# Perceiver block on one core: state-space prologue reordered, recurrent attention's own products formed chunk by chunk

## The chip, the cores and the metric

One core of a Trainium2 chip runs the whole program. Times are device microseconds of that core from start to end of one execution; lower is better. The kernel before took 1006.06 us as the median of three runs (1005.78 to 1008.32).

## What is computed

The input x is 64 sequences of 32 tokens with 128 features (2048 tokens), with a context of 257 tokens per sequence. Six blocks follow each other, each on the LayerNorm of x, and each result is added to x. Cut to what matters here:

```python
x = x + L0_xattn(ctx, ctx, ln(x))            # one head
x = x + L0_attn(ln(x))                       # selective state space, below
x = x + L0_ffn(ln(x))                        # ternary weights, int8 activations, depthwise convolution
x = x + L1_xattn(ln(x), ctx, ctx, mask)      # 16 heads
x = x + L1_attn(ln(x))                       # recurrent attention, below
x = x + L1_ffn(ln(x))                        # top-1 of 8 experts

# L0_attn
xz = x @ w_in.T + b_in
x_ssm, z = split(xz); z = silu(z)
dt = softplus(x_ssm @ w_dt.T + b_dt)
Bm, Cm = x_ssm @ w_B.T + b_B, x_ssm @ w_C.T + b_C
h = exp(A * dt) * h + dt * Bm * x_ssm        # for each of 16 states, scan over 32 tokens
y = (sum(h * Cm) + D * x_ssm) * z
out = layernorm(y @ w_out.T + b_out + x) * gamma + beta

# L0_ffn: weight_quant
scale = 1 / clip(mean(abs(w)), 1e-5)
wq = clip(round(w * scale), -1, 1) / scale

# L1_attn, per head h: state of 128 x 32
o_t = r_t @ (H + bonus * k_t v_t^T)          # "own product": r_t * bonus * k_t, summed, times v_t
H = H * exp(w_t) + k_t v_t^T
```

## The kernel before

The program is written out by hand: one function per stage and engine (`a_pe`, `b_dve`, ...), the stages A to F being the six blocks. Each engine runs its functions in order, A to F, and engines wait for each other on counting semaphores. So the order on an engine is the order of the code, and an instruction that waits holds everything behind it on its engine. SP issues nearly all DMAs, in order too. There are 16 tiles of 128 tokens, in four chunks of 512 (`NC`, index `c`).

A LayerNorm is spread over four engines: `ln_dve` makes statistics and variance per chunk (L216 to L223), `ln_pool` raises the variance to the power -1/2 (L247), the first chunks are normalised by ACT (`ln_half`, L239, `SPLIT` says how many), the rest by DVE (L230), `ln_pe` transposes (L263) and `ln_act` copies to `xnT` (L273).

**Stage A, cross-attention.** A software pipeline over 16 tiles (`pipeline`, L275), step t working on tiles t down to t-4; DVE's step is the row maximum (L466), the context sum (L474), the update of x (L481) and a reciprocal (L485). The last eight steps are written out behind the loop.

**Stage B, state space.** The prologue runs the LayerNorm over all chunks, with two input products per chunk on PE (`inputs`: x half L639, gate half L642), copied by ACT (L709, SiLU at L712). Then per chunk the time-step product (L648) and the B/C product (L652, 96 rows, three copies of 32), which DVE (L761) and ACT (L716, L719) take out of PSUM. B and C are kept in `b_part` as three bf16 parts that add up to the float: cast, subtract, cast, subtract, cast over all 2048 tokens on DVE (L769, L773). ACT makes the softplus (L724, L725), DVE adds and multiplies (L778, L779). Then 32 turns (16 states, two halves of the tokens): PE spreads B and C over all partitions (L671), DVE multiplies (`drive`, L786) and scans (L803), ACT makes the decay (L733) and copies C (L741), POOL multiplies (L632), PE sums over the states (L665). Between prologue and scan POOL adds two biases to the residual (L617, L620) and converts the mask (L626), which SP writes to DRAM for stage D (16 DMAs, L542), followed by the first context loads (L546).

**Stage C, quantised MLP.** DVE begins with the sums of the absolute weights (L864), which PE totals (L945), quantises both weights (L875 to L877), then LayerNorm and per chunk the activation scales, for which PE waits (L953). PE and ACT also make the keys and values of stage D in here, tile by tile (`keys_pe`, L578, L582; ACT L599, L602).

**Stage E, recurrent attention.** Twenty units (4 chunks, 5 mixes in the order w, r, g, v, k). Per unit PE makes the mix (`mixing`, L1493, L1496), DVE the mixed input in two instructions (L1679, L1682), PE the projections of it (`product`, L1473), which leave PSUM through six banks by ACT or DVE (L1673) in the order of the table `outs`. Behind the last unit DVE forms r * bonus * k for each head over all tokens (L1692), PE sums it with a vector of ones into 32 rows per head (L1546), DVE multiplies with v (L1696), ACT exponentiates the decays (L1635); then five levels of products follow (`jobs`: PE L1564, DVE L1704, L1713, L1719).

## Time and profile before

| what | value |
|---|---|
| median of three runs | 1006.06 us (1005.78 to 1008.32) |
| the profiled execution, its own time | 999.61 us |
| span of that execution | 997.7 us, 17409 instructions |
| busy, share of the span | PE 75%, DVE 64%, ACT 49%, POOL 41% |
| granted TensorE clock, mean | 0.886 of full speed |
| chain of waits, by engine | PE 26%, POOL 14%, issue 13%, DVE 12%, DMA 5%, ACT 5% |

The span runs from the first to the last instruction; the execution's own time also has what lies around it. All sums below are made against 999.61. The shares are averages over six stages with different limits, so the windows and the timeline of one stage are read for anything that is said of that stage. In the timeline a row is a start, a duration, an engine, a line, the operation, output and input, a count, and in brackets the idle time before with what ended it. The scan of stage B takes 117.5 to 236.5 us, stage C lasts to 393, stage D to 658, the projections of stage E 679 to 755, stage F begins at about 855.

### The profile page before, as it was taken

What the parts mean: (1) busy time and instruction counts of PE and PEld (TensorE: products, weight loads), DVE (VectorE), ACT (ScalarE), POOL (GpSimd) and SP (SyncE); (2) the same over time, 40 slices, a digit from 0 to 9 for tenths busy, and PEclk for the clock granted to TensorE, in tenths of its full rate; (3) what the DMA queues carried; (4) which work ended last, traced back from release to release, by engine and by line L of the source; (5) the groups of instructions that cost most, each with busy time, mean ns of one, the idle gap of its engine ahead of it and who ended that gap; (6) DMA issues with size and microseconds to landing.
All of it is one profiled execution on the core that took longest, in us unless ns stands there. A gap on an engine that the chain in (4) does not pass through costs nothing.

```text
span 997.7 us, 17409 instructions
## 1 busy us (share of the span) xinstructions
PE 746.5 (75%) x5978; PEld 463.1 (46%) x5987; DVE 636.1 (64%) x1331; ACT 490.8 (49%) x1097; POOL 407.0 (41%) x488
## 2 busy tenths in 40 slices
PE   5996387778397664899999999868997665606885
PEld 3663033235275453455555555432332554606785
DVE  3344899997843567577776777663656998622332
ACT  4765766552266755676667767623354233401111
POOL 3006166664100001788888888610000332154553
PEclk9997699999889967799999999968999667657999
DMA  9623760001668730033333333200004000017783
GB/s 250 254 85 122 188 194 0 1 0 42 213 187 259 233 112 1 24 108 110 111 112 109 100 109 111 65 1 0 22 11 116 2 3 2 1 69 260 255 267 126
DMA packets 64758, 105.66 MB, mean 106 GB/s; under 512 B 7914, under 2 KB 47980, under 8 KB 64448
## 3 DMA queue, kind: packets, MB, share of 16 engines
q1 hardware_dynamic: 59888, 83.69, 28.7%
q0 software_dynamic: 4816, 21.26, 6.1%
q8 instruction: 33, 0.54, 0.2%
q14 instruction: 21, 0.17, 0.1%
HBM read 72.25 MB, written 33.14 MB: 106 GB/s over the span
## 4 chain that ended last, share of the span: by engine, by line
PE 26%; POOL 14%; issue 13%; DVE 12%; DMA 5%; ACT 5%; POOLq 1%; SPq 1%; another core or an unknown queue 0%; DVEq 0%; ACTq 0%
POOL arena L1141 6%; PE psum L1473 5%; POOL arena L1133 4%; PE psum L1848 3%; DMA arena<-sorted 3%; PE psum L578 3%; DVE arena L1713 3%; PE psum L582 2%; PE psum L1858 1%; POOL sorted L1795 1%; DVE arena L1719 1%; PE psum L1546 1%; DMA keys<-ring 1%; PE psum L263 1%; POOL arena L1148 1%
## 5 line engine op out<-in xcount | busy, mean ns | idle before, releaser
L1275 ACT ACTIVATE arena<-psum,arena 128x257 f32<-128x257 f32 x256 | 119.1, 471 | 69.2 <-DVE arena L1309 69.2
L1141 POOL TENSOR_TENSOR arena<-arena 128x512 f32<-128x512 f32 x128 | 133.1, 1040 | 41.2 <-DVE arena L1316 41.2
L247 POOL TENSOR_TENSOR ln_rstd<-ln_var,neg_half 128x4 f32<-128x4 f32 x32 | 32.4, 1013 | 251.8 <-DVE ln_var L223 250.9
L632 POOL TENSOR_TENSOR arena<-arena 128x1024 f32<-128x1024 f32 x32 | 75.3, 2356 | 56.8 <-DVE arena L803 35.3
L1309 DVE TENSOR_REDUCE arena<-psum 128x2 f32<-128x514 f32 x128 | 88.0, 687 | 13.3 <-PE psum L1183 12.8
L1193 PE MATMUL psum<-constants,arena 128*128 128x128 f32 x512 | 84.9, 289 | 15.4 <-POOL arena L1141 13.1
L1183 PE MATMUL psum<-ring,arena 64*128 64x257 f32 x512 | 91.5, 435 | 3.9 <-POOL arena L1133 2.7
L1193 PEld LDWEIGHTS psum<-constants,arena 128*128 128x128 f32 x512 | 54.3, 142 | 64.1 <-POOL arena L1141 44.8
L1460 POOL TENSOR_TENSOR arena<-arena 128x1024 f32<-128x1024 f32 (+3 forms) x16 | 19.3, 1207 | 148.7 <-DVE arena L1719 148.7
L803 DVE TENSOR_TENSOR_SCAN arena<-arena,psum 128x1024 f32<-128x1024 f32 x32 | 73.2, 2286 | 2.8
L671 PE MATMUL psum<-arena 128*128 128x512 bf16 x123 | 34.9, 405 | 38.6 <-DVE arena L803 20.5
L665 PE MATMUL psum<-arena,constants 128*128 128x512 f32 x128 | 60.3, 595 | 4.4 <-POOL arena L632 3.0
L1878 ACT ACTIVATE arena<-psum 128x512 f32<-128x512 f32 x23 | 13.7, 597 | 99.8 <-PE psum L1848 99.8
L1473 PE MATMUL psum<-ring,weights 128*128 128x512 f32 (+2 forms) x128 | 56.1, 632 | 2.8 <-DVE ring L1682 2.8
L1133 POOL TENSOR_TENSOR arena<-constants,arena 128x128 f32<-128x128 f32 x128 | 55.8, 457 | 1.7 <-ACT arena L1269 1.7
L733 ACT ACTIVATE arena<-arena 128x992 f32<-128x992 f32 x32 | 35.6, 1120 | 41.2 <-DVE arena L803 35.9
L582 PE MATMUL psum<-ring,weights 128*128 128x344 f32 x96 | 37.8, 503 | 19.4 <-ACT ring L602 19.1
L1316 DVE RECIPROCAL arena<-arena 128x2 f32<-128x2 f32 x128 | 20.3, 158 | 49.9 <-ACT arena L1275 49.9
L1183 PEld LDWEIGHTS psum<-ring,arena 64*128 64x128 f32 x512 | 39.3, 188 | 27.4 <-issue 21.5
L1275 ACT ACTIVATION_READ_ACCUMULATOR arena<-psum,arena 128x1 f32 x256 | 50.2, 196 | 0.0
L1848 PE MATMUL psum<-arena,ring 128*128 128x128 f32 x368 | 48.8, 289 | 0.0
L1848 PEld LDWEIGHTS psum<-arena,ring 128*128 128x128 f32 x368 | 46.1, 204 | 0.4
(294 smaller groups left out, 1664.0 us busy)
## 6 DMA issues: line engine op xcount, KB each, us to landing
ring<-keys SPq DMA_DIRECT2D x64, 386.0 KB, 3.1
arena<-in_ctxT SPq DMA_DIRECT2D x16, 516.0 KB, 4.2
keys<-ring SPq DMA_DIRECT2D x16, 516.0 KB, 9.7
ring<-in_ctxT SPq DMA_DIRECT2D x16, 516.0 KB, 4.2
keys<-ring SPq DMA_DIRECT2D x64, 129.0 KB, 3.7
keys<-ring SPq DMA_DIRECT2D x8, 512.0 KB, 4.9
keys<-v_tok SPq DMA_DIRECT2D x8, 512.0 KB, 4.8
sorted<-blank SPq DMA_DIRECT2D x1, 2967.0 KB, 11.3
```

The lines of the kernel that those rows point to most:

```text
L582: pe.matmul(k_bank[i % 2][:, 0:KU], w("xk"), k_ctx[t % 2][:, u * KU:(u + 1) * KU], start=True, stop=True).then_inc(sem("k_p"), 1)
L632: pool.tensor_tensor(b_hc[q % 4], b_c[q % 4], b_h[q % 2], ALU.mult).then_inc(sem("b_hc"), 1)
L665: ins = pe.matmul(b_Y[:, c * CH:(c + 1) * CH], ident, b_hc[q % 4][:, c * CH:(c + 1) * CH], start=(n == 0), stop=(n == NSTATE - 1), skip_gr ...
L803: dve.tensor_tensor_scan(b_h[q % 2], b_a[q % 4], b_u[q % 2], 0.0, ALU.mult, ALU.add)\
L1133: ins = pool.tensor_tensor(d_qb[j % 2][:, h * P:(h + 1) * P].rearrange("p (h s) -> p h s", s=S), const(sel).rearrange("p (h s) -> p h s", ...
L1141: pool.tensor_tensor(d_p[j % 2][:, cs, 0:KB * P], d_p[j % 2][:, cs, 0:KB * P], d_rs[j % 2][:, cs].unsqueeze(2).broadcast_to([P, 2, KB * P] ...
L1183: ins = pe.matmul(bank[2 * half + i][:, 0:K2], d_qb[j % 2][rows, half * P:(half + 1) * P], d_keys[j % 4][rows, half * K2P:half * K2P + K2] ...
L1193: ins = pe.transpose(bank[4 + half][:, (c * KB + k) * P:(c * KB + k + 1) * P], d_p[j % 2][:, 2 * half + c, k * P:(k + 1) * P], ident)
L1275: ins = act.activation(d_p[j % 2][:, c, 0:K2], bank[c][:, 0:K2], ACT.Exp, bias=d_nmax[j % 2][:, c:c + 1], accum_out=d_sum[j % 2][:, c:c + 1])
L1309: dve.tensor_reduce(d_nmax[j % 2][:, cs], banks(2 * half, 2).rearrange("p (c k) -> p c k", c=2)[:, :, 0:K2], AX.X, ALU.max, negate=True).t ...
L1473: ins = pe.matmul(bank[2 + o[0] % 6][0:m, :], lhsT, rhs, start=True, stop=True)
L1848: ins = pe.matmul(bank[2 * half + b][:, k * P:(k + 1) * P], ring[:, slot, at:at + P], f_xe[b], start=True, stop=True)
```

## The change

In the prologue of stage B:

- DVE's sums of absolute weights (from stage C) and the statistics of B's LayerNorm move into the last eight steps of stage A (`late`, tables `STATS` and `W_SUMS`).
- Chunks 0 and 1 are normalised on POOL (subtract, power, multiply), 2 and 3 on DVE; ACT's part and two small DVE instructions go. PE's transposes use bank 7 first, then bank 6.
- ACT copies x right behind each transposed chunk. The gate half of the input product goes behind the B/C products, into banks of its own, and its SiLU behind the softplus.
- ACT writes the B/C product straight to bf16 (`b_part`), and DVE takes the remainder from PSUM, 64 rows per chunk, one chunk behind (`left`). Of the five serial instructions over 2048 tokens three stay.
- Mean and quantising of the MLP's weights (from stage C) come in between, written in place over `W`.
- ACT's decays wait for the first of DVE's two products.
- POOL's biases and mask conversion are cut in pieces that stand between products of the scan.

In stage C what moved goes, and one semaphore per chunk becomes one wait. In stage E the product r * bonus * k and its sum over ones are made per chunk, one chunk behind, between units (`own`, `diagonal`, a `diag` entry in `outs`), the last one behind the last unit; ACT's decays are exponentiated per chunk ahead of the gate's copy; the fifth mix's input is kept at 32 rows of its own for each chunk (`e_xlB`, now in `W`).

```diff
-        SPLIT = {0: 2, 1: 2, 4: 2, 5: 2, 6: 2, 7: 2}
+        SPLIT = {0: 2, 4: 2, 5: 2, 6: 2, 7: 2}
...
+            STATS = {13: (0, 1), 14: (2, 3), 15: (4, 5), 16: (6, 7), 17: (8, 9, 10), 18: (11, 12, 13), 19: (14, 15)}
+            W_SUMS = {12: ("w1T",), 13: ("w2T",)}
...
+            pipeline(dve, step, NT, A_LAG, 1, 1, late)
...
         def b_pool(pool):
-            ln_pool(pool, 1)
+            for c in range(NC):
+                tiles = slice(4 * c, 4 * c + 4)
+                pool.wait_ge(sem("ln_var"), NC + c + 1)
+                if c < 2:
+                    pool.tensor_tensor(xn_tok[:, tiles, :], x_tok[:, tiles, :],
+                                       ln_mv[:, tiles, 0:1].broadcast_to([P, TPC, D]), ALU.subtract)
+                pool.tensor_tensor(ln_rstd[:, tiles], ln_var[:, tiles], neg_half[:, :], ALU.pow)\
+                    .then_inc(sem("ln_rstd"), 1)
+                if c < 2:
+                    pool.wait_ge(sem("ln_rstd"), NC + c + 1)
+                    pool.tensor_tensor(xn_tok[:, tiles, :], xn_tok[:, tiles, :],
+                                       ln_rstd[:, tiles].unsqueeze(2).broadcast_to([P, TPC, D]), ALU.mult)\
+                        .then_inc(sem("ln_xn"), 1)
...
+                if q in (3, 5, 7, 9):
+                    tiles = slice(2 * q - 6, 2 * q - 2)
+                    pool.tensor_copy(k_mf[:, tiles, 0:K2], k_mask[:, tiles, 0:K2]).then_inc(sem("k_m"), 1)
+                if 10 <= q < 26 and q % 2 == 0:
...
                 if c >= 2:
-                    pe.wait_ge(sem("b_bc"), c - 1)
+                    pe.wait_ge(sem("b_left"), c - 1)
                 pe.matmul(bank[6 + c % 2][0:BC, :], w("wBCT"), b_xs[:, c * CH:(c + 1) * CH], start=True, stop=True)\
                   .then_inc(sem("b_bcp"), 1)
...
+            for c in range(NC):
+                if c >= 2:
+                    pe.wait_ge(sem("b_left"), c + 1)
+                pe.matmul(bank[4 + c], w("winT", D, 2 * D), xnT[:, c * CH:(c + 1) * CH], start=True, stop=True)\
+                  .then_inc(sem("b_zp"), 1)
...
+            for c in range(NC):
+                act.wait_ge(sem("b_zp"), c + 1)
+                act.activation(b_z[:, c * CH:(c + 1) * CH], bank[4 + c], ACT.Silu, bias=vec("bin", 1))\
+                   .then_inc(sem("b_z"), 1)
             act.wait_ge(sem("b_dt"), 1)
...
+            def left(c):
+                at = slice(c * CH, (c + 1) * CH)
+                dve.wait_ge(sem("b_bc"), c + 1)
+                dve.scalar_tensor_tensor(out=b_left[0:2 * third, at], in0=bank[6 + c % 2][0:2 * third, :],
+                                         scalar=vec("bBC")[0:2 * third, :], in1=b_part[0:2 * third, at],
+                                         op0=ALU.add, op1=ALU.subtract).then_inc(sem("b_left"), 1)
...
+            link(dve, "dve", dve.tensor_copy(b_part[0:2 * third, :], b_left[0:2 * third, :]))
+            link(dve, "dve", dve.tensor_tensor(b_left[0:third, :], b_left[0:third, :], b_part[0:third, :], ALU.subtract))
+            dve.tensor_copy(b_part[0:third, :], b_left[0:third, :]).then_inc(sem("dve_once"), 1)
...
-            outs += [(q + 4, "k", h, "dve") for h in range(RH)] + [(q + 2, "g", 0, "act")]
+            outs += [(q + 4, "k", h, "dve") for h in range(RH)]
+            outs += [(q + 4, "diag", c - 1, "dve")] if c else []
+            outs += [(q + 2, "g", 0, "act")]
+        outs += [(5 * NC, "diag", NC - 1, "dve")]
...
+            def diagonal(c):
+                pe.wait_ge(sem("e_ruk"), RH * (c + 1))
+                e, n = out_count[o[0] - 6]
+                pe.wait_ge(sem("e_left_" + e), n)
+                for h in range(RH):
+                    ins = pe.matmul(bank[2 + o[0] % 6][32 * h:32 * h + 32, :], const("ones", 0, 32), chunk(e_ruk, h),
+                                    start=True, stop=True)
...
+                if kind == "g":
+                    act.wait_ge(sem("e_left_act"), w_count[c])
+                    decay = e_e.rearrange("p (h t) -> p h t", h=RH)[:, :, c * CH:(c + 1) * CH]
+                    act.activation(decay, decay, ACT.Exp, scale=-1.0).then_inc(sem("e_decay"), 1)
...
                 if q >= 1:
                     evacuate(q - 1)
+                if c and q % 5 < RH:
+                    own(c - 1, q % 5)
             evacuate(len(units) - 1)
+            for h in range(RH):
+                own(NC - 1, h)
+            evacuate(len(units))
```

The order of instructions shows what moved, at three places. First DVE at the end of stage B's prologue, before, from the first cast of B and C to the first drive (arena is the tensor that holds all of stage B's tiles; the two products over 2048 tokens stand ahead of the drive):

```order
L769 CAST arena<-arena 96x2048
L773 TENSOR_TENSOR arena<-arena 64x2048
L769 CAST arena<-arena 64x2048
L773 TENSOR_TENSOR arena<-arena 32x2048
L769 CAST arena<-arena 32x2048
L776 TENSOR_SCALAR arena<-arena 128x16
L778 TENSOR_TENSOR arena<-arena 128x2048
L779 TENSOR_TENSOR arena<-arena 128x2048
L786 TENSOR_TENSOR psum<-psum,arena 128x1024
```

and now, up to the first of these two products (L858):

```order
L846 CAST arena<-arena 64x2048
L847 TENSOR_TENSOR arena<-arena 32x2048
L848 CAST arena<-arena 32x2048
L850 RECIPROCAL c_winv<-c_wmean 128x2
L852 TENSOR_SCALAR weights<-weights,c_winv 128x512
L853 TENSOR_SCALAR weights<-weights 128x512
L854 TENSOR_SCALAR weights<-weights 128x512
L852 TENSOR_SCALAR weights<-weights,c_winv 128x512
L853 TENSOR_SCALAR weights<-weights 128x512
L854 TENSOR_SCALAR weights<-weights 128x512
L856 TENSOR_SCALAR arena<-arena 128x16
L858 TENSOR_TENSOR arena<-arena 128x2048
```

One cast and one subtract over 2048 tokens are gone (four 64-row instructions ahead of this stand for them), and seven instructions on the weights stand ahead of the products.

Second, PE in stage E, from the second chunk's values to the mixes that follow its last projections, before (L1529 makes the values token by token, L1473 is `product`, L1493 and L1496 are `mixing`):

```order
L1529 MATMUL psum<-weights,ring 128x128 x4
L1493 MATMUL psum<-ring,weights 128x512 x2
L1473 MATMUL psum<-ring,weights 128x512 x6
L1496 MATMUL psum<-xn_tok,weights 128x512
L1493 MATMUL psum<-ring,weights 128x512
```

and now (L1613, L1546, L1567 and L1570 are the same operations, L1585 is `diagonal`):

```order
L1613 MATMUL psum<-weights,ring 128x128 x4
L1567 MATMUL psum<-ring,weights 128x512 x2
L1546 MATMUL psum<-ring,weights 128x512 x4
L1585 MATMUL psum<-xn_tok,constants 32x512 x4
L1546 MATMUL psum<-ring,weights 128x512 x2
L1570 MATMUL psum<-weights 128x512
L1567 MATMUL psum<-ring,weights 128x512
```

Four products with 32 output rows come between the four k products and the gate's, ahead of the wait for the next mixed input.

Third, DVE at the same place, from the copy of v to the next chunk's r input, before (L1679 and L1682 form a mixed input, L1673 empties a bank):

```order
L1673 COPY arena<-psum 128x512
L1679 SCALAR_TENSOR_TENSOR ring<-psum,vectors,ring 128x512
L1682 TENSOR_TENSOR ring<-ring,xnT 128x512
L1673 COPY arena<-psum 128x512 x4
L1679 SCALAR_TENSOR_TENSOR ring<-psum,vectors,ring 128x512
L1682 TENSOR_TENSOR ring<-ring,xnT 128x512
```

and now (L1774, L1777 and L1758 are these, L1766 is `own`, L1753 the multiply with v):

```order
L1758 COPY arena<-psum 128x512
L1774 SCALAR_TENSOR_TENSOR ring<-psum,vectors,ring 128x512
L1777 TENSOR_TENSOR ring<-ring,xnT 128x512
L1758 COPY arena<-psum 128x512 x4
L1753 TENSOR_TENSOR xnT<-psum,arena 128x512
L1766 SCALAR_TENSOR_TENSOR xn_tok<-arena,vectors 128x512
L1774 SCALAR_TENSOR_TENSOR ring<-psum,vectors,ring 128x512
L1777 TENSOR_TENSOR ring<-ring,xnT 128x512
```

Behind the four copies of k come the multiply and one product, ahead of the r input for which PE waits.

## Rows read from the trace of the kernel before

**Rows 1.** Windows: length; PE, PEld, DVE, ACT, POOL busy (x); PEclk; DMA share; GB/s.

```profile
75.40:117.50 42.10, 22.09 (x53) 9.77 (x54) 25.09 (x66) 24.60 (x35) 17.53 (x11) 0.76 0.54 142
117.50:236.50 119.00, 88.00 (x248) 34.11 (x253) 111.58 (x67) 67.12 (x64) 75.34 (x32) 0.97 0.20 56
256.40:275.20 18.80, 3.67 (x24) 2.80 (x23) 15.68 (x74) 2.73 (x6) 4.05 (x4) 0.75 0.57 169
679.00:754.90 75.90, 71.89 (x200) 27.31 (x200) 41.16 (x61) 29.24 (x50) 0.00 (x0) 0.96 0.06 17
754.90:773.30 18.40, 13.70 (x35) 3.41 (x36) 11.48 (x5) 10.40 (x6) 0.00 (x0) 0.91 0.50 131
```

**Rows 2.** Timeline, DVE in cross-attention's tail: start us, us, instruction, idle before.

```profile
62.21 0.42 DVE L466 TENSOR_REDUCE arena<-psum 128x1 f32<-128x257 f32 x1 [0.40 <-PE psum L367]
...
72.58 0.35 DVE L474 SCALAR_TENSOR_TENSOR arena<-arena,psum 128x128 f32<-128x128 f32 x1 [0.43 <-PE psum L378]
...
75.03 0.35 DVE L481 SCALAR_TENSOR_TENSOR x_tok<-psum,arena,x_tok 128x128 f32<-128x128 f32 x1 [0.64 <-PE psum L399]
```

**Rows 3.** Timeline, all engines, state-space prologue.

```profile
81.64 1.07 POOL L247 TENSOR_TENSOR ln_rstd<-ln_var,neg_half 128x4 f32<-128x4 f32 x1 [0.39 <-DVE ln_var L223]
...
82.08 2.14 DVE L230 TENSOR_SCALAR xn_tok<-x_tok,ln_mv,ln_rstd 128x128 f32<-128x128 f32 x8 [0.51 <-ACT xn_tok L239]
...
82.09 1.11 PE L263 MATMUL psum<-constants,xn_tok 128*128 128x128 f32 x4 [0.36 <-ACT xn_tok L239]
...
96.13 1.02 PE L648 MATMUL psum<-arena,weights 128*128 128x512 f32 x2
...
104.41 1.22 DVE L769 CAST arena<-arena 96x2048 bf16<-96x2048 f32 x1
...
107.73 1.28 ACT L725 ACT_TABLE_LOAD   x1
...
109.02 1.91 ACT L725 ACTIVATE arena<-arena 128x2048 f32<-128x2048 f32 x1
...
112.89 2.29 DVE L778 TENSOR_TENSOR arena<-arena 128x2048 f32<-128x2048 f32 x1
...
117.54 1.23 DVE L786 TENSOR_TENSOR psum<-psum,arena 128x1024 f32<-128x1024 f32 x1
```

**Rows 4.** Timeline, one turn of the scan loop (32 alike).

```profile
170.11 1.21 DVE L786 TENSOR_TENSOR psum<-psum,arena 128x1024 f32<-128x1024 f32 x1
...
170.33 2.36 POOL L632 TENSOR_TENSOR arena<-arena 128x1024 f32<-128x1024 f32 x1 [1.13 <-DVE arena L803]
...
173.61 1.21 DVE L786 TENSOR_TENSOR psum<-psum,arena 128x1024 f32<-128x1024 f32 x1
```

**Rows 5.** Timeline, DVE and then PE at the MLP's head.

```profile
256.55 1.28 DVE L864 TENSOR_REDUCE arena<-weights 128x1 f32<-128x512 f32 x2
...
261.26 0.48 DVE L875 TENSOR_SCALAR arena<-weights,arena 128x512 f32<-128x512 f32 x1
...
263.90 0.86 DVE L216 BATCH_NORM_STATS2 ln_st<-x_tok 128x6 f32<-128x128 f32 x4
...
275.20 2.05 PE L953 MATMUL psum<-constants,arena 128*128 128x128 f32 x8 [14.37 <-DVEq L885]
```

**Rows 6.** Timeline, PE in cross-attention (first row), then recurrent attention.

```profile
64.60 0.64 PE L367 MATMUL psum<-arena 128*32 128x257 f32 x8
...
719.90 0.74 DVE L1679 SCALAR_TENSOR_TENSOR ring<-psum,vectors,ring 128x512 f32<-128x512 f32 x1
...
721.43 0.69 PE L1493 MATMUL psum<-ring,weights 32*128 32x512 f32 x1
...
749.39 4.65 PE L1473 MATMUL psum<-ring,weights 128*128 128x512 f32 x10
...
754.86 2.35 DVE L1692 SCALAR_TENSOR_TENSOR xn_tok<-arena,vectors 128x2048 f32<-128x2048 f32 x1 [1.14 <-ACT arena L1632]
...
773.35 4.06 PE L1564 MATMUL psum<-arena 128*64 128x64 f32 x128 [1.41 <-DVE xnT L1696]
```

216 lines of the change are left out of this document (122 added, 94 removed).

## The prediction

> **What bounds the kernel now.** I read the windows by stage first, then the timeline inside each stretch that the change touches. The kernel is a string of stages, each with a limit of its own, so the shares of the whole span decide nothing. Three stretches matter. From 75.4 to 117.5 (42.1 us) no engine is busy for more than 60% of the time [rows 1]: this is the state-space prologue, a relay over DVE, POOL, PE and ACT. From 117.5 to 236.5 DVE is 94% busy, with one multiply and one scan every 3.5 us [rows 1, 4]. From 679 to 754.9 PE is 95% busy at a granted clock of 0.96, DVE only 54%; the 18.4 us behind it have 11.5 of DVE and 13.7 of PE, mostly one after the other [rows 1]. A fourth stretch, 256.4 to 275.2, is DVE alone (15.7 us of 18.8): PE sits 14.37 us until DVE has the first quantisation scales [rows 1, 5].
>
> **Part 1, the prologue.** Before, the last state update of cross-attention starts at 75.03 and the first drive of the scan at 117.54 [rows 2, 3]. I lay the new order against these clocks.
> - *LayerNorm statistics inside attention's tail.* The weight sum (0.64, half of the 1.28 row) and the statistics stand behind a step's last DVE instruction, ahead of the next step's maximum. That maximum was preceded by 0.40 us of idle [rows 2] and ACT's exponential starts a further half microsecond after it, so about 0.9 us of each step is free; the steps with 1.1 us overrun by 0.2 to 0.3. In the last five steps the accumulation at 72.58 slips by about 1.0, and the statistics in front of the last update add 0.5: the last update ends at 76.9 in place of 75.4. What follows it is two statistics, four aggregations and the variance, 1.2 us with handoffs: the last variance is there at 78.6. Before, DVE first normalised a chunk at 82.08 [rows 3].
> - *Normalising.* POOL makes chunks 0 and 1: per chunk a subtract, a power (1.07) and a multiply, the wide ones at 1.2 each, half of the 2.36 of a 1024-wide product [rows 3, 4]. Chunk 0 is done long before, chunk 1 at 77.5, when PE can use it. Power 3 ends at 79.8, and DVE's four instructions on chunk 3, 0.27 each [rows 3], at 80.9.
> - *Projections.* Only the x half stays in the LayerNorm loop; the gate half goes behind all of this, and ACT's copy of x follows chunk by chunk. Transpose, copy and product of chunk 3 (0.6, 0.6, 0.9) and its copy end at 84.6. PE starts the time-step and B/C products at 83.8, not 96.13 [rows 3]. Four pairs take 1.7 each (two products at 0.86, [rows 6]): 90.7. With ACT's copy 0.7 and the 64-row remainder 0.75 on DVE behind others, 93.0.
> - *Remainders.* DVE's last serial piece was cast, subtract, cast, subtract, cast, 1.22 and 2.29 each: 8.2 with the two subtracts. Now it is cast, subtract, cast: 4.8 with handoffs, 97.9 [rows 3].
> - *Weights.* Their mean and the six quantising instructions come in here: 2.64 (261.26 to 263.90) and 0.5 for reciprocal and handoffs [rows 5]. 101.0. ACT's exponential and logarithm end near 98 (1.91 each, [rows 3]), so they hide.
> - *Steps.* Two products at 2.29 to 2.32 [rows 3]: 105.6.
> The granted clock averages 0.76 over this stretch, and four transposes took 1.11 right after PE's idle time [rows 1, 3]; I add 0.9 for products that still meet the low level. Drive at 106.5, a term of **-11.0**. Ends: -12.5 (no low clock, no slip of the tail) and -6 (everything at the low level, and DVE's remainders late by a bank).
>
> The gates' activation needs its cover: ACT makes it behind the logarithm, four copies of 0.6 and a table load of 1.28 on each side [rows 3], done at 102.7; the first decay needs the step sizes, at 103.3. With 0.6 us to spare it costs nothing; were ACT later than that, the first scan would be late by the difference.
>
> DVE against POOL: power 3 on POOL lies beside DVE's normalising of chunk 2. In the row of before, POOL's power runs from 81.64 for 1.07 us and DVE starts its eight instructions at 82.08, inside it, at the 0.27 of all others [rows 3]: no cost. The Trainium skill says otherwise (SBUF — State Buffer, Who interferes with whom: a DVE instruction in a two-port mode and a GpSimd one exclude each other for a whole instruction); by it chunk 2 would wait up to 1 us and the total would be 1.0 higher. I go by the row.
>
> **Part 2, POOL's work inside the scan.** POOL's product takes 2.36 of each 3.5 us [rows 4]. Four casts of about 1024 columns come behind products 3, 5, 7 and 9, at most 2.36 each by that row; eight adds of 512 columns, 1.2 each, behind every second one from 10 to 24. Two turns of 3.5 must hold two products and one extra: 7.1 at the worst for a cast, 5.9 for an add, and nobody needs a product before two turns later. Cost 0. DVE's instructions there read one operand from PSUM and showed no stretch beside POOL. SP's 16 mask writes wait for the last cast, some 40 us later than before, and the two context loads queued behind them with them; the scans go on to 236.5 [rows 1] and the first reader stands behind those. If POOL did fall behind, the cost would be the four casts' excess, under 3.
>
> **Part 3, quantising gone from the MLP's head.** Between 256.4 and 263.90 DVE had a constant, two sums, a wait for PE, and eight instructions. What stays is 0.7 us of memsets and one cast. 7.5 - 0.7 = 6.8 earlier, and PE, whose only wait is for this, follows [rows 5]. The key projections of the first four tiles are done at 260.8 in both (275.20 less 14.37). Term **-6.8**; other end -3, if the writes of those keys then hold ACT.
>
> **Part 4, recurrent attention.** Removed behind the projections: four DVE products of 2.35, 16 PE products, one wide multiply, from 754.86 until PE starts the first level at 773.35 [rows 6]. In its place:
> - In the loop, per chunk, four DVE products of 0.74, one multiply of 0.7, and on PE four products with 32 output rows each. The latter go to four column groups. Nearest row: eight records (four products of 257 columns, same four groups) in 0.64 us [rows 6]; doubled to 512 columns, 1.3. One after another would be 4 x 0.86 = 3.4. I take 1.3, since the row has the same layout. Two of the four sets lie in the loop's PE-bound part: 2.6.
> - PE waits for DVE's mixed input at the start of each unit. At 721.43 it took the input that DVE had begun at 719.90 and finished at 721.37 [rows 6]: no slack. Now the multiply and one product (1.4) stand in front of it: 1.3 net of what PE itself is later. Two more places lose 0.3 and 0.2. Sum 1.8.
> - One gain: two pairs of mixing products that shared a row group no longer do; DVE is what is waited for there, so 0 to -1, taken as 0.
> - Tail: PE's last key products end at 752.8, the third set at 754.1; multiply, 754.9; four products of 0.74, 757.9; last set, 759.3; multiply, 760.0; the zero fill and handoffs, 761.0. Plus the loop's 4.4: 765.4 against 773.35. Term **-7.9**. Ends: -10 and, sets one after another (4 x 2.1 more), about 0. ACT's decays (1.9 each) fall into an idle stretch ahead of the gate's copy.
> The Trainium skill (TensorE: Matmul & The Clock Gate, Packing small matmuls) has products on separate tiles span about as long as one of them; by that the time is the first rival's.
>
> Sum: -11.0 - 6.8 - 7.9 = -25.7. The profiled execution took 999.61 (span 997.7), so 973.9 for its like; the median of the runs shown is 6.45 higher, 1006.06, and I state the time on it: **980.4**. A difference under 0.3% (3 us) is within what this measurement can tell; the three runs spread over 2.5.
>
> **Rivals.**
> - *Sets overlap wholly* (0.12): four products take the 0.86 of one, a set 0.9 in place of 1.3. 4 x 0.4 = 1.6 less: 978.8. Against: eight records of 257 columns took 0.64, where one product of that width would be 0.43 [rows 6].
> - *Recurrent attention gives nothing* (0.18): sets run one after another, or DVE's inserted products starve PE more often. For: PE had no slack at 721.43. Against: the four-group row. 1006.06 - 17.8 = 988.3.
> - *The prologue gives half* (0.11): low clock, or ACT late with the gates. For: the clock of 0.76. 985.9.
> - *The MLP's head gives nothing* (0.07): keys' writes and ACT set the pace as they do later in that stage. For: 15 us of DVE idle appear once scales are out. Against: PE waits on DVE alone. 987.2.
> - *Slower* (0.03): PE's clock in the projections. The granted clock there is 0.96 because PE hardly rests. If the waits for DVE's extra products recur every unit, the clock falls to its lower level, 0.5 (1.2 GHz). 71.9 us of busy PE at clock c cost 71.9 x (0.96/c - 1): at 0.5 it is +66.1, so 1046.5 with the three terms kept. It decides the sign from c = 0.71, where it eats the 25.7. Against: 1.8 us of stalls in 80.
> - *It does not do what it says* (0.03): the relay of the prologue finds another late member and the loop stalls, together within 3 us of before.
> Forecast: 0.46.
>
> **The numbers.** Range: the lower ends together (-12.5, -6.8, -10) give 976.8, and runs of one kernel differ by up to 6.5 between the profiled execution and the median, of which I give 5: low 972. The upper ends of parts 1 and 4 (-6 and 0) with part 3 kept give 993.3: high 993. The chances: faster 0.94, within 0.3% 0.03, slower 0.03.
>
> **What would show it.** First drive 31 us behind cross-attention's end, not 42; first level of scans unchanged at 3.5 us a turn; PE's wait for the first scales near 7 us; four 32-row products in about 1.3 us; PE busy share in the projections still over 90% and clock over 0.9; from the last key product to the first level under 9 us. Wrong if sets take 3.4, if scans stretch beyond 3.5, or if PE's clock in the projections falls.

## The result, and the profile after

The changed kernel takes 972.99 us (median of four runs, 969.92 to 977.06) where the kernel before takes 1005.92 (four runs, 1002.02 to 1008.32): a ratio of 0.9679, 95% interval 0.9623 to 0.9734. The forecast was 980.4 with a range of 972 to 993. The profiled execution took 969.92 us, span 968.1, against 999.61 and 997.7: 29.6 of span are gone. The sum of the prediction was 25.7. The median lies 1.0 above the lower end of the range.

Windows of the changed kernel; columns as in [rows 1]:

```profile
78.04:98.00 19.96, 15.96 (x46) 6.85 (x46) 14.96 (x36) 15.14 (x21) 2.82 (x5) 1.00 0.49 153
98.00:105.80 7.80, 2.48 (x6) 0.56 (x6) 7.53 (x12) 7.06 (x9) 0.00 (x0) 0.58 0.00 0
105.76:224.70 118.94, 90.22 (x252) 34.40 (x253) 111.60 (x66) 65.14 (x62) 88.85 (x44) 0.96 0.32 81
659.60:735.60 76.00, 71.40 (x213) 26.59 (x214) 49.18 (x73) 35.40 (x51) 0.00 (x0) 0.96 0.05 14
735.90:744.90 9.00, 5.75 (x23) 1.05 (x22) 4.89 (x8) 3.88 (x3) 0.00 (x0) 0.78 0.77 162
```

The prologue, 42.1 us before [rows 1], is 27.7 now (78.04 to 105.76), and three of four engines are busy for most of it. In its first 20 us the granted clock is 1.00 (2.4 GHz), where the whole prologue had 0.76; the low stretch comes at the end, where PE has next to nothing to do. The scan is as long as before with 13.5 us more of POOL. The projections keep their clock of 0.96.

The timeline of the prologue, one row for each step of the relay (last update of x; POOL's two last powers; DVE's normalising; first time-step product; first 64-row cast; quantising; first product over 2048 tokens; decays; first drive):

```profile
77.71 0.33 DVE L493 SCALAR_TENSOR_TENSOR x_tok<-psum,arena,x_tok 128x128 f32<-128x128 f32 x1
...
78.27 2.00 POOL L655 TENSOR_TENSOR ln_rstd<-ln_var,neg_half 128x4 f32<-128x4 f32 x2
...
79.38 2.14 DVE L814 TENSOR_SCALAR xn_tok<-x_tok,ln_mv,ln_rstd 128x128 f32<-128x128 f32 x8 [0.32 <-POOL ln_rstd L655]
...
84.29 1.02 PE L695 MATMUL psum<-arena,weights 128*128 128x512 f32 x2
...
93.37 1.22 DVE L846 CAST arena<-arena 64x2048 bf16<-64x2048 f32 x1
...
98.26 0.49 DVE L852 TENSOR_SCALAR weights<-weights,c_winv 128x512 f32<-128x512 f32 x1
...
101.11 2.29 DVE L858 TENSOR_TENSOR arena<-arena 128x2048 f32<-128x2048 f32 x1
...
103.43 4.16 ACT L791 ACTIVATE arena<-arena 128x992 f32<-128x992 f32 x4 [0.71 <-DVE arena L858]
...
105.76 1.23 DVE L867 TENSOR_TENSOR psum<-psum,arena 128x1024 f32<-128x1024 f32 x1
```

From the start of the last update to the first drive it is 28.05 us, against 42.51 [rows 2, 3]. ACT waits 0.71 for DVE in front of the decays, so the gates' activation is hidden with that much to spare (0.6 in the prediction).

One turn of the scan, with one of POOL's inserted adds, and PE at the MLP's head:

```profile
151.31 1.21 DVE L867 TENSOR_TENSOR psum<-psum,arena 128x1024 f32<-128x1024 f32 x1
...
151.53 2.36 POOL L673 TENSOR_TENSOR arena<-arena 128x1024 f32<-128x1024 f32 x1 [1.09 <-issue]
...
153.84 1.27 POOL L681 TENSOR_TENSOR xn_tok<-xn_tok,rows 128x512 f32<-128x512 f32 x1
...
154.81 1.21 DVE L867 TENSOR_TENSOR psum<-psum,arena 128x1024 f32<-128x1024 f32 x1
...
256.70 1.62 PE L1016 MATMUL psum<-constants,arena 128*128 128x128 f32 x6 [7.03 <-DVEq L950]
```

A turn is 3.50 us as in [rows 4]; PE's wait for the first scales is 7.03 in place of 14.37 [rows 5].

PE and DVE in recurrent attention, around one in-loop set (L1585) and behind the projections (L1546 is `product`, L1753 the multiply with v, L1766 `own`, L1632 the zero fill, L1644 the first level, L1796 DVE's first product of a level):

```profile
695.87 3.70 PE L1546 MATMUL psum<-ring,weights 128*128 128x512 f32 x8
699.50 1.07 PE L1585 MATMUL psum<-xn_tok,constants 128*32 128x512 f32 x8
700.50 2.18 PE L1546 MATMUL psum<-ring,weights 64*128 64x512 f32 x4
703.42 0.69 PE L1570 MATMUL psum<-weights 32*128 32x512 f32 x1 [0.75 <-DVE ring L1777]
703.43 0.69 PE L1567 MATMUL psum<-ring,weights 32*128 32x512 f32 x1
...
737.87 2.73 DVE L1766 SCALAR_TENSOR_TENSOR xn_tok<-arena,vectors 128x512 f32<-128x512 f32 x4
740.66 1.63 PE L1585 MATMUL psum<-xn_tok,constants 128*32 128x512 f32 x8 [2.41 <-DVE xn_tok L1766]
742.33 0.69 DVE L1753 TENSOR_TENSOR xnT<-psum,arena 128x512 f32<-128x512 f32 x1 [1.73 <-PE psum L1585]
743.12 1.87 PE L1632 MATMUL psum<-zeros 128*128 128x512 bf16 x4 [0.84 <-issue]
744.92 5.33 PE L1644 MATMUL psum<-arena 128*64 128x64 f32 x128
747.04 0.69 DVE L1796 TENSOR_TENSOR ring<-psum,constants 128x512 f32<-128x512 f32 x1 [4.02 <-PE psum L1644]
```

A set stands in PE's queue for 1.00 us (699.50 to 700.50). Behind the projections, where PE had waited 2.41 for DVE, 1.63, 1.87 and 5.33 are prices of the lower clock: the same set took 1.07 in the loop, three of the four zero fills 0.81 before, the same first level 4.06 before [rows 6]; the window above has 0.78.

**Where the 29.6 went.** The runs below repeat some stretches to a few hundredths of a microsecond, and others vary. Cut at fixed marks, before and after (us):

| stretch | before | after | difference |
|---|---|---|---|
| start to the 13th tile's maximum in cross-attention | 59.12 | 61.06 | +1.94 |
| from there to the last update of x | 15.91 | 16.65 | +0.74 |
| last update to first drive | 42.51 | 28.05 | -14.46 |
| first drive to PE's first scales | 157.66 | 150.94 | -6.72 |
| first scales to recurrent attention's first mix | 404.13 | 402.91 | -1.22 |
| first mix to DVE's first level product | 95.32 | 87.43 | -7.89 |
| from there to the end of the span | 223.1 | 221.1 | -2.0 |

The parts that the change touches give 13.72, 6.72 and 7.89, together 28.3; the rest belongs to stages in which engines wait for DMA, which also differ between executions of one kernel (below). The first stretch shows it: PE waits for the context, before (first) and after (second):

```profile
33.58 0.64 PE L367 MATMUL psum<-arena 128*32 128x257 f32 x8 [0.91 <-DMA arena<-in_ctxT]
```

```profile
34.01 0.69 PE L379 MATMUL psum<-arena 128*32 128x257 f32 x8 [3.45 <-DMA arena<-in_ctxT]
```

### The profile page after: what moved, and what is told of

The parts are those of the page before. It is cut to its first block, busy times and chain, and to the rows that moved or that the text cites. A ratio compares the mean times of both kernels' runs of the same rounds, so it can differ in the third digit from the quotient of the medians.

```text
span 968.1 us, 17444 instructions
## 1 busy us (share of the span) xinstructions
PE 739.1 (76%) x5987; PEld 460.2 (48%) x5987; DVE 635.5 (66%) x1345; ACT 487.5 (50%) x1088; POOL 412.5 (43%) x499
## 4 chain that ended last, share of the span: by engine, by line
PE 25%; DVE 14%; POOL 14%; issue 13%; ACT 5%; DMA 4%; POOLq 1%; SPq 0%; DVEq 0%; ACTq 0%
POOL arena L1204 7%; PE psum L1546 5%; POOL arena L1196 4%; PE psum L1940 3%; DMA arena<-sorted 3%; DVE arena L1805 3%; PE psum L614 2%; POOL sorted L1887 1%; PE psum L1950 1%; PE psum L618 1%; DVE arena L1811 1%; DVE xn_tok L231 1%; DMA keys<-ring 1%; POOL arena L1211 1%; PE psum L269 1%
## 5 line engine op out<-in xcount | busy, mean ns | idle before, releaser
L248 POOL TENSOR_TENSOR ln_rstd<-ln_var,neg_half 128x4 f32<-128x4 f32 x28 | 28.4, 1015 | 187.0 <-DVE ln_var L224 186.4
L1970 ACT ACTIVATE arena<-psum 128x512 f32<-128x512 f32 x23 | 13.7, 597 | 97.4 <-PE psum L1940 97.4
L1546 PE MATMUL psum<-ring,weights 128*128 128x512 f32 (+2 forms) x128 | 56.9, 634 | 3.8 <-DVE ring L1777 3.8
L1246 PEld LDWEIGHTS psum<-ring,arena 64*128 64x128 f32 x512 | 39.2, 187 | 27.7 <-issue 21.7
L1644 PE MATMUL psum<-arena 128*64 128x64 f32 x640 | 33.7, 283 | 16.8 <-ACT arena L1724 10.0
```

The lines of the kernel that those rows point to most:

```text
L1246: ins = pe.matmul(bank[2 * half + i][:, 0:K2], d_qb[j % 2][rows, half * P:(half + 1) * P], d_keys[j % 4][rows, half * K2P:half * K2P + K2] ...
L1546: ins = pe.matmul(bank[2 + o[0] % 6][0:m, :], lhsT, rhs, start=True, stop=True)
```

## Experiments

The 95% interval of each ratio to the kernel before is some 0.8 to 1.5% wide, more than most of these edits are worth. So the verdicts are read from the stretches of each profiled execution:

| kernel | 13th max to update | update to drive | drive to scales | mix to level | median (ratio, interval) |
|---|---|---|---|---|---|
| before | 15.91 | 42.51 | 157.66 | 95.32 | |
| `before_again` | 15.91 | 43.55 | 158.87 | 95.27 | 1007.19, one run |
| after | 16.65 | 28.05 | 150.94 | 87.43 | 972.99 (0.9679, 0.9623 to 0.9734) |
| `after_again` | 16.66 | 28.05 | 150.95 | 87.46 | 977.31 (0.9749, 0.9703 to 0.9794) |
| `recurrent_as_before` | 16.66 | 28.04 | 150.95 | 95.26 | 980.9 (0.9803, 0.9729 to 0.9877) |
| `weights_in_mlp` | 16.66 | 25.21 | 157.64 | 87.34 | 978.6 (0.9754, 0.9691 to 0.9818) |
| `weights_early` | 17.19 | 25.49 | 150.93 | 86.96 | 971.55 (0.9687, 0.9618 to 0.9755) |
| `level_first` | 16.66 | 28.05 | 150.94 | 81.05 | 966.93 (0.9637, 0.9580 to 0.9693) |
| `gate_in_loop` | 16.66 | 30.44 | 150.92 | 87.14 | 979.99 (0.9772, 0.9697 to 0.9847) |
| `stats_behind` | 15.92 | 36.13 | 150.95 | 87.17 | 984.51 (0.9810, 0.9743 to 0.9876) |
| `remainders_serial` | 16.66 | 30.83 | 150.95 | 86.91 | 981.17 (0.9787, 0.9731 to 0.9844) |
| `own_ahead` | 16.66 | 28.05 | 150.93 | 87.43 | 971.32 (0.9679, 0.9618 to 0.9741) |
| `extra_sets` | 16.65 | 28.05 | 150.94 | 91.94 | 982.53, one run |
| `both` | 17.19 | 25.68 | 150.95 | 81.07 | 963.36 (0.9652, 0.9608 to 0.9695) |

The medians can differ by more than the stretches. `own_ahead`, which is the changed kernel in another writing (below), ran on one chip with `gate_in_loop` and `stats_behind`; their medians are 8.7 and 13.2 above it, their stretches 2.4 and 7.3. So a median alone confirms none of these edits, and where one falls on the expected time, some of that is luck.

**Both kernels again.** No edit.

> The kernel before, once more, for the stretches that the change doesn't touch. In the traces so far cross-attention's maximum of the 13th tile starts anywhere from 57.7 to 61.7 us, and the stretch from the MLP's first scales to recurrent attention's first mix takes 402.9 to 411.7. Theory: both are arrivals of DMAs and not the change; then this trace, too, falls in these ranges, while its own three stretches repeat: drive 42.5 behind the last update, scales behind the first drive as before (157.7), 95.3 from the first mix to DVE's first level product. Rival (the change makes cross-attention start 1.9 later and stages C and D 1.2 shorter): 59.1 and 404.1 again, each to 0.3.

> The changed kernel once more, on the chip of the other kernels of this set. Theory: 28.05 us from the last update to the first drive, 150.9 from there to the first scales, 87.4 from the first mix to DVE's first level product; ratio to the kernel before 0.965 to 0.972.

The mark of the 13th tile is at 61.42 in `before_again` and anywhere from 57.70 to 61.74 in the changed kernel and its variants; first scales to first mix is 407.60, against 402.91 to 411.71. So the +1.94 and the -1.22 of the table above lie within what one kernel varies by, and the rival falls. Two of the three stretches of the kernel before missed what was expected of them: they do not repeat. Its prologue is 43.55 here, and the timeline of PE shows why: a gate product (L642) comes 0.69 later to its end, and the four transposes behind it take another 0.35 more (0.95 against 0.60). The row of `before_again`, and the one of the first trace:

```profile
87.01 1.91 PE L642 MATMUL psum<-xnT,weights 128*128 128x512 f32 x2
88.72 0.95 PE L263 MATMUL psum<-constants,xn_tok 128*128 128x128 f32 x4
...
265.42 0.16 DVE L872 TENSOR_SCALAR arena<-psum 128x2 f32<-128x2 f32 x1 [3.51 <-PE psum L945]
```

```profile
84.71 1.19 PE L642 MATMUL psum<-xnT,weights 128*128 128x512 f32 x2
85.73 0.60 PE L263 MATMUL psum<-constants,xn_tok 128*128 128x128 f32 x4
...
260.86 0.16 DVE L872 TENSOR_SCALAR arena<-psum 128x2 f32<-128x2 f32 x1 [2.28 <-PE psum L945]
```

The old relay left PE idle (5.65 us ahead of its first transpose in the first trace) and then ran it partly at the low clock, for longer in one execution than in the other: the granted clock is 0.77 from 86 to 101 here and 0.84 in the same 15 us of the first trace. The new one repeats to 0.01 at a clock of 1.00. The last row of each is the other stretch that doesn't repeat, drive to scales: DVE waited 3.51 and 2.28 for PE's total of the weights, a wait that the change takes out of the MLP's head. The ratio of `after_again` is above the expected 0.965 to 0.972, with an interval that overlaps it.

**Recurrent attention undone.**

```diff
-                    if c:
-                        diagonal(c - 1)
...
+            for h in range(RH):
+                pe.wait_ge(sem("e_ruk"), h + 1)
+                for c in range(NC):
+                    ins = pe.matmul(bank[c][32 * h:32 * h + 32, :], const("ones", 0, 32), chunk(e_ruk[h % 2], c),
```

> The changed kernel with recurrent attention as it was before the change (r * bonus * k and its sum over ones behind the projections, decays exponentiated there too). Theory: the two prologue parts give -11.0 to -13.7 and -6.8 whatever recurrent attention does, and its own part is worth 7.9. So the stretch from the first mix to DVE's first product of the first level is 95.3 us long as before, not 87.4, and the time is about 973 + 7.9 = 980.9 us, some 25 us (2.5%) under the kernel before. Rival (recurrent attention gives nothing and the 7.9 of the two traces is drift of other stages): about 973.

95.26 against 87.43 to 87.46: the part is worth 7.8. The rival falls by this stretch; that the median is the expected 980.9 to the tenth is luck, as four executions spread from 978.89 to 991.33.

**Weights back in the MLP.**

```diff
-            W_SUMS = {12: ("w1T",), 13: ("w2T",)}
+            W_SUMS = {}
...
         def c_dve(dve):
+            for k, name in enumerate(("w1T", "w2T")):
+                ins = dve.tensor_reduce(c_wsum[:, k:k + 1], w(name), AX.X, ALU.add, apply_absolute_value=True)
```

> The changed kernel with the sums, the mean and the quantising of the MLP's weights back at the head of stage C. Theory: DVE's head of the MLP grows by 6.8 (PE waits about 14 us for the first scales again, not 7.0) and the prologue loses the 2.9 between DVE's last cast and its first product over 2048 tokens, so the net is +3.9: about 977. Rival (the MLP's head is paced by the keys' writes and by ACT, DVE's 6.8 there are hidden): only the 2.9 shows, about 970.

PE at the MLP's head in that kernel:

```profile
261.10 1.19 PE L1015 MATMUL psum<-constants,arena 128*128 128x128 f32 x4 [14.37 <-DVEq L946]
```

The old wait of 14.37 is back, 6.7 longer in the stretch, and the prologue is 2.84 shorter: net 3.9, as the theory has it. The stretch is then 157.64, the 157.66 of the kernel before, although POOL's additions still stand inside the scan: they cost nothing visible. The tail of cross-attention stays at 16.66 without the weights' sums, so these fitted into DVE's slack, and the whole 0.74 of slip is the statistics'.

**Weights earlier still.**

```diff
-            W_SUMS = {12: ("w1T",), 13: ("w2T",)}
+            W_SUMS = {8: ("w1T",), 9: ("w2T",)}
...
+                if 11 <= t < 17:
+                    k, i = (t - 11) // 3, (t - 11) % 3
...
-            pipeline(dve, step, NT, A_LAG, 1, 1, late)
+            pipeline(dve, step, NT, A_LAG, 1, 2, late)
```

> The changed kernel with the weights' sums, mean and quantising inside the last twelve steps of cross-attention, where DVE has about 0.9 us of slack in a step, in place of the last eight steps (sums) and the prologue (the rest). Theory: DVE's 2.9 between its last cast and its first product over 2048 tokens go, the tail of cross-attention slips by up to 0.5: 2.4 to 2.9 less, about 970.4, first drive 25.2 to 25.7 us behind the last update of x and not 28.05. ACT has the logarithm 0.5 ahead of DVE's last cast and the first decay done at about 103.8 on the old clock, before the scan at 104.3. Rival (ACT is the bound once DVE is earlier: gates and decays late): under 1 less, about 972.

25.49 for the relay and 17.19 for the tail: 2.56 less and 0.54 more, 2.0 net. ACT is not the bound, but it is close to it: its decays follow its table load without a gap, at 102.87, so that the first (1.05) is done 0.5 ahead of the first scan at 104.39.

**The gate half back in the loop.**

```diff
+                if c >= 2:
+                    pe.wait_ge(sem("b_z"), c - 1)
+                pe.matmul(bank[4 + c % 2], w("winT", D, 2 * D), xnT[:, c * CH:(c + 1) * CH], start=True, stop=True)\
+                  .then_inc(sem("b_zp"), 1)
...
+                act.activation(b_z[:, c * CH:(c + 1) * CH], bank[4 + c % 2], ACT.Silu, bias=vec("bin", 1))\
```

> The changed kernel with the gate half of the input product and its SiLU back in the LayerNorm loop, behind each chunk's x half. Theory: PE's four extra products (0.86 each) and ACT's four SiLUs (0.7 each) then lie on the relay, of which the last two chunks' are not hidden: the first time-step product comes 1.7 us later and the first drive 1.7 to 2.5 later than 28.05 us behind the last update of x; about 975. Rival (what bounds the end of the prologue is ACT with logarithm, gates and decays, behind 97.7): taking the gates out of there costs nothing or gains up to 1, 972 to 973.

2.39 more, so the gates belong behind the logarithm. All of it is there at the first time-step product, which starts 8.96 behind the last update and not 6.58 (2.38 later, where 1.7 was expected). The median, 980, is 5 above the 975 expected; the profiled execution has 411.71 between scales and first mix, 3.6 more than `own_ahead` on the same chip, a stretch that the edit doesn't touch.

**Statistics behind cross-attention.**

```diff
-            STATS = {13: (0, 1), 14: (2, 3), 15: (4, 5), 16: (6, 7), 17: (8, 9, 10), 18: (11, 12, 13), 19: (14, 15)}
...
             pipeline(dve, step, NT, A_LAG, 1, 1, late)
+            for t in range(NC):
+                behind(t)
```

> The changed kernel with all sixteen statistics, aggregations and variances behind cross-attention's last update of x instead of inside its last steps. Theory: the last update comes 0.7 us earlier (no slip), but POOL's relay (three steps of 1.05 for chunks 0 and 1, two powers of 1.04) then begins at the first variance: the last power ends about 8.9 us behind the first variance, so 6.6 later than at 80.27; first drive about 33.9 to 34.7 us behind the last update, not 28.05; in all +5.8, about 979. Rival (time-step and B/C products and DVE's remainders set the pace, the start of the relay has slack): under 2 more, below 975.

POOL's first and last step of the LayerNorm there, and PE's product on chunk 1:

```profile
75.99 1.04 POOL L659 TENSOR_TENSOR xn_tok<-x_tok,ln_mv 128x512 f32<-128x512 f32 x1 [54.83 <-DVE ln_var L522]
...
82.17 2.01 POOL L661 TENSOR_TENSOR ln_rstd<-ln_var,neg_half 128x4 f32<-128x4 f32 x2
...
83.18 1.92 PE L695 MATMUL psum<-xnT,weights 128*128 128x512 f32 x2
```

The slip is gone (15.92), and the relay is 8.1 longer: 7.3 net where 5.8 was expected. The direction and the place hold. The size was 1.5 short. The last power ends 10.1 us behind the start of the last update (2.6 in the changed kernel); less the 0.7 of slip that is 6.8 later, near the 6.6 expected. But the 5.8 in all let 0.8 of these be made up further on, and instead 0.5 more is lost behind them: PE, idle for 5.21 us ahead of its transposes, takes 1.92 for a product that takes 1.02 in the changed kernel. Of the pieces undone here it is the largest of the prologue.

**Remainders serial.**

```diff
-                         scalar=vec("bBC")[0:2 * third, :], in1=b_part[0:2 * third, at],
...
+            link(dve, "dve", dve.tensor_copy(b_part[0:BC, :], b_left[0:BC, :]))
+            link(dve, "dve", dve.tensor_tensor(b_left[0:2 * third, :], b_left[0:2 * third, :], b_part[0:2 * third, :],
```

> The changed kernel with ACT writing the B/C product as floats and DVE's five serial instructions over 2048 tokens in place of four 64-row remainders and three. Theory: DVE's serial piece is 8.2 to 8.4 long and starts 0.8 earlier, when ACT's last copy is there, so first drive +2.7 to +3.0: 30.8 to 31.1 us behind the last update; about 976 where the changed kernel has 973. Rival (the logarithm and the gates on ACT are what the drive waits for): under 1.

2.78 more, as worked out, with DVE's serial piece from 90.39 to 98.74 in that trace.

**DVE's own products ahead of the mixed input.**

```diff
             for q, (c, n) in enumerate(units):
+                if c and q % 5:
+                    own(c - 1, q % 5 - 1)
                 dve.wait_ge(sem("e_x5"), q + 1)
...
-                if c and q % 5 < RH:
-                    own(c - 1, q % 5)
```

> The changed kernel with DVE's twelve own products of the first three chunks each ahead of the next mixed input instead of behind the banks it empties. It tests the rival by which DVE's extra work starves PE until its clock falls. Theory: PE, which waits for DVE at the start of units, loses up to 0.74 at each of twelve places, most of it where a unit has one or two products: 3 to 6 us more from the first mix to the last key product (72.9 now), the granted clock there stays above 0.9; about 977. Rival (the waits bring the clock down): granted clock under 0.85 in the projections, 80 us or more for the stretch, above 981.

The experiment tests nothing: the end of one unit and the head of the next are the same place in DVE's order, so the kernel is the changed one, written differently. Its 87.43 us, the same six waits of PE and the same granted clock (0.96) are one more repeat. The rival of a falling clock was therefore not tried; what speaks against it is the clock of 0.96 in the windows.

**Extra sets.** The kernel forms sets whose results are overwritten.

```diff
+                if c == 0:
+                    for h in range(RH):
+                        pe.matmul(bank[2 + o[0] % 6][0:32, :], const("ones", 0, 32), chunk(e_ruk, h),
...
+                if c == 1:
+                    for i in range(2):
+                        for h in range(RH):
+                            pe.matmul(bank[2 + o[0] % 6][32 * h:32 * h + 32, :], const("ones", 0, 32), chunk(e_ruk, h),
```

> The changed kernel with work added to measure a set of four 32-row products over ones: at the first in-loop set four more such products that all go to the first column group (overwritten afterwards), at the second set eight more that go to the four groups as the set itself does. Theory (products in different column groups overlap, those in one group do not): the first place takes 4 x 0.86 = 3.4 more than the 1.07 of a set, the second 2 x 1.0 = 2.0 more. Rival (a set costs what its bytes cost wherever it goes): both cost about 1.0 for four products.

PE at both places (L1586: one column group; L1591: two extra sets over four groups; L1594: the set itself; the last row is the set behind the projections):

```profile
705.01 3.19 PE L1586 MATMUL psum<-xn_tok,constants 128*32 128x512 f32 x7
707.62 0.63 PE L1594 MATMUL psum<-xn_tok,constants 128*32 128x512 f32 x3
708.04 0.59 PE L1586 MATMUL psum<-xn_tok,constants 128*32 128x512 f32 x1
708.07 1.42 PE L1594 MATMUL psum<-xn_tok,constants 128*32 128x512 f32 x5
709.42 1.75 PE L1546 MATMUL psum<-ring,weights 64*128 64x512 f32 x3
...
726.42 1.92 PE L1591 MATMUL psum<-xn_tok,constants 128*32 128x512 f32 x16
728.16 1.04 PE L1594 MATMUL psum<-xn_tok,constants 128*32 128x512 f32 x8
...
751.32 1.07 PE L1594 MATMUL psum<-xn_tok,constants 128*32 128x512 f32 x8 [2.41 <-DVE xn_tok L1775]
```

PE's next product starts 4.41 behind the first, 1.00 of which is the set: four products in one column group cost 3.41. Over four groups eight cost 1.74 (726.42 to 728.16), so 0.87 for four, the price of a single one. Both halves of the theory hold, the second with 1.7 in place of 2.0. All 5.1 of it is still there when the last set starts (86.19 behind the first mix, against 81.05). The whole stretch grows by 4.5 only, because this last set takes 1.07 here and 1.63 in the changed kernel; why it escapes the low clock is open.

**The first level ahead of the last own products.**

```diff
-            diagonal(NC - 1)
-            pe.wait_ge(sem("e_left_dve"), seen["dve"])
+            pe.wait_ge(sem("e_left_dve"), k_count[NC - 1])
...
                 decayed(l, 1)
+                if l == 0:
+                    diagonal(NC - 1)
+                if l == 1:
+                    cleared()
...
+                if m == 1:
+                    evacuate(len(units))
```

> The changed kernel with the first level's products of recurrent attention ahead of the last chunk's own products on PE, and DVE's multiply of that set behind the first head's three instructions. Theory: PE's first level needs only r and k, not the own products, and stands behind them for the order alone; it then begins near 738.3 instead of 744.9, beside DVE's four own products, which end at 740.6; DVE's first product of the first level comes at 740.7 instead of 747.0, and the multiply of 0.7 comes back later: 5.7 less, about 967.3. Rival A (the values that SP loads into v_left land at about 740, those of later levels at 755 to 758: the sums over them then wait): under 3 less, above 970. Rival B (PE at the low clock behind its idle time is what takes 744.9 to 747.0): the first level's products still take 5.3, and the gain is under 5.

The timeline there, DVE and PE:

```profile
739.64 2.73 DVE L1771 SCALAR_TENSOR_TENSOR xn_tok<-arena,vectors 128x512 f32<-128x512 f32 x4
...
739.95 2.14 PE L1645 MATMUL psum<-arena 128*64 128x64 f32 x64
...
742.42 1.07 PE L1585 MATMUL psum<-xn_tok,constants 128*32 128x512 f32 x8 [0.34 <-DVE xn_tok L1771]
742.46 0.69 DVE L1801 TENSOR_TENSOR ring<-psum,constants 128x512 f32<-128x512 f32 x1
```

Two heads of the first level (64 records) lie beside DVE's own products, and the set is back at 1.07 with no low clock. DVE's first level product comes 81.05 behind the first mix, 6.4 earlier, as expected. Whether the 0.7 is given back can't be told: stage E's first addition to x stands 158.08 behind the first mix, against 162.81 to 164.77 in the traces that have the change's recurrent attention without other edits to it, 4.7 to 6.7 less. Both rivals fall: the gain is over 5 at the level, and the first level's products take 2.14 for two heads, 4.3 in all and not 5.3.

**Both together.** The edits of `weights_early` and `level_first`.

> The changed kernel with the weights made inside cross-attention's last twelve steps and the first level's products ahead of the last own products, together. Theory: the two stretches don't share anything, so 25.5 us from update to drive with 0.5 of slip ahead of it, and 81.0 from the first mix to DVE's first level product with 0.7 given back: 2.0 + 5.7 = 7.7 under the changed kernel of this set. Rival (one of the two is absorbed by a DMA that comes when it comes: the values' loads, or stage D's context): under 5.

The stretches add up as expected (25.68, 17.19, 81.07). The medians differ by 14, more than the 7.7 worked out. In the profiled executions most of the excess lies in a stretch that neither edit touches: from stage E's first addition to x to the end of the span it is 140.5 here, 150.6 in `after_again`, 143.9 in the changed kernel's first trace, and up to 151.0 in the others. PE waits for DMA in there, and in `after_again` more often:

```profile
886.77 0.48 PE L1930 MATMUL psum<-constants,arena 128*128 128x128 f32 x1 [3.38 <-DMA arena<-sorted]
```

This version beats both kernels on the chip where all three ran; how much of the 14 is its own beyond the stretches' 8 is not settled by these runs.

## Why the prediction came out right, and where it missed

- *The bound by stages.* It held: the stretches that were named are those that moved, and the scan between them didn't. First to last scan is 110.8 in both traces (118.88 to 229.68, 107.10 to 217.92).
- *Part 1, forecast 11.0, measured 13.7.* The size was off. (a) "0.9 for products that still meet the low level": none did, the clock is 1.00 until 98. (b) The slip of cross-attention's tail was 0.74, not 1.5. (c) Behind the tail the steps came as laid out, each a little earlier: on the clock of before, that is less the 1.94 of DMA, the remainders end at 96.2 (97.9 forecast), the weights at 99.1 (101.0), the drive comes at 103.8 (106.5). The lower end of the term, -12.5, had (a) and part of (b), and was still 1.2 short: by 78.3 on that clock, where 79.8 was forecast, POOL's last power is done. Of this 1.5 the slip is 0.8. The rest is the way from the last update to the last variance, 1.0 measured: the prediction gives it 1.2 but counts 1.7 (76.9 to 78.6), a sum that doesn't come out. The pieces as undone one by one: statistics in the tail 7.3, serial remainders 2.8, the gates' place 2.4; the weights cost 2.8 in the prologue, 3.1 in the sum. That is 9.7 net of 13.7. The rest, normalising on POOL and the copies and banks in their new order, was not undone by a run, and the pieces may overlap.
- *The gates' cover.* The prediction has the first scan late by whatever ACT exceeds 0.6. That condition was too strict: in `weights_early` the decays start 0.19 ahead of the first drive, 2.33 in the changed kernel, and from drive to scales it is 150.93 and 150.94. Only the first decay is needed by the first scan.
- *DVE beside POOL.* POOL's two powers run from 78.27 to 80.27 and DVE's normalising starts at 79.38, inside the second: eight instructions in 2.14, the 0.27 each of [rows 3]. The row was right. The exclusion that the Trainium skill describes (SBUF — State Buffer, Who interferes with whom) cost nothing visible for this pair; the trace disagrees with its use here.
- *Part 2, forecast 0, measured 0.* A cast took 1.05 (at most 2.36 was allowed), an add 1.27 (1.2).
- *Part 3, forecast 6.8, measured 6.7,* and `weights_in_mlp` gives it back.
- *Part 4, forecast 7.9, measured 7.9,* but from terms that missed and made up for each other, which is luck. The forecast's own mark, PE's start on the first level, came 8.7 earlier (94.02 to 85.31 behind the first mix). The loop grew by 2.83 where 4.4 was forecast. Its two sets cost 1.00 each, not 1.3. Of the stalls, the one with 1.3 cost 0.8 (from one mix to the next 11.57 before and 13.35 now, a set included). The other two waits, 0.51 each, are the other face of the mixing pairs. Two of these pairs ran one behind the other before and start together now; one of the two, before and after:

```profile
701.55 1.12 PE L1493 MATMUL psum<-ring,weights 32*128 32x512 f32 x2
702.51 1.02 PE L1496 MATMUL psum<-xn_tok,weights 32*128 32x512 f32 x2
```

```profile
681.83 0.69 PE L1567 MATMUL psum<-ring,weights 32*128 32x512 f32 x1
681.84 0.69 PE L1570 MATMUL psum<-weights 32*128 32x512 f32 x1
```

  From such a pair to the next mix it is 8.24 in place of 8.31 and 8.32, so PE's gain turned into waiting for DVE, as the prediction said when it took the pairs as 0. In `recurrent_as_before` the pairs are serial again; no run undid them alone. Behind the loop the last set took 0.6 more than in it, and between the first level's start and DVE's first product 0.8 more went by than before, at the lower clock, which the prediction had at full price.
- *A reading that is too strong:* of the 18.4 us behind the projections the prediction says that DVE and PE work mostly one after the other. Their 11.5 and 13.7 add to 25.2, so at least 6.8 lay side by side. Nothing was summed from it.
- *The first rival had the mechanism right.* The row with 0.64 for eight records was read as 1.3 for a set. A record's length holds the last product's tail: a single 512-column product reads 1.02 (84.29 above) and its successor starts 0.86 behind it (85.15). Read so, the row's 0.64 is 0.57 from start to start (PE's next product stands at 65.17), that is 0.43 for one product and 0.14 more, and the set of twice the width is 0.86 and 0.14, the 1.00 measured: a full overlap. The Trainium skill's rule (TensorE: Matmul & The Clock Gate, Packing small matmuls) agrees with `extra_sets`, 0.87 for four products against 0.86 for one. The forecast on it was worth 1.6.
- *The total.* The sum was 25.7, the touched stretches gave 28.3, the medians differ by 32.9 in one set of runs and 24.0 in another (1001.32 and 977.31). Of the distance of 7.4 to the forecast 2.6 are mis-sized terms and 1.4 are the stretches outside the change. The other 3.4 come from the step from a profiled execution to a median: 6.45 were added, as before, but the changed kernel's profiled execution lies 3.07 under its median. That offset belongs to the executions and not to the change.

## What to carry to other kernels

In a relay over several engines take the start-to-start distances of its steps, not the lengths of records, and ask of each step whether it can stand in the stage before; that gave more here (7.3) than the shortened remainders (2.8). Where work is moved ahead of a wait, look next at what the tail of that wait still holds for the order alone: the first level's products needed nothing of the last own products, and swapping them was worth almost as much (6.4) as the whole rewrite of that part (7.9). Before an order is tested, write both orders out; the end of one iteration and the head of the next are one place.

## What was not expected of the hardware

- A stretch of the changed program repeats to 0.01 to 0.5 us between chips and executions where engines alone pace it (28.04 or 28.05 for update to drive in six executions), while stretches with waits for DMA in them vary by 4 (start of cross-attention, 57.7 to 61.7), by 9 (scales to mix, 402.9 to 411.7) and by 10 (stage E's first addition to the end, 140.5 to 151.0). Differences of the whole time below 1% say little of such a kernel; the stretches do.
- A relay with idle time on PE pays the low clock by different amounts in different executions (42.51 and 43.55 for the same code); in the changed relay PE is kept at work, the clock is 1.00 and six executions agree to 0.01. That the clock is the whole reason was not tried by itself.
- Products in one column group queued whole (3.41 for four), those in four groups ran as one (0.87), in the same place of the same program.
